# A cross-attention and expert layer on one core: attended values computed one pair later, behind the next scores

## The edit

- A(n-2) is issued in step n right behind S(n), from pair 2 on; it was A(n-1) behind K. In pair 7 and in pair 0 of groups 1 to 3, A(n-1) also follows at the old place, so that a group's values are complete at its end.
- For pairs 2 to 7 a_hi(n-2) moves on ScalarE behind exps(n), and a_lo(n-2) on VectorE behind the reciprocals of step n; before they stood ahead of exps(n) and of maxima(n). For pairs 0 and 1 they stay.
- The logits of the group before move ahead of the projections in their step.
- In pair 6, x_turned goes ahead of c_turned on both engines.
- The first mask is made by VectorE behind its first x_turned, no longer by ScalarE ahead of it.
- Three of the first product's 24 matmuls of `last_out` are done in step 30, six in step 31, and it uses `bank_q` in place of `bank_m`; a wait for the logits moves down to where `bank_m` is used again.

```diff
@@ VectorE
+                add_mask(0)
                 dve.wait_ge(s["biased"], 16)
...
-                    if n >= 2 and p >= 2:
-                        a_lo(n - 2)
                     maxima(n)
...
                     reciprocals(n, 1)
+                    if p >= 2:
+                        a_lo(n - 2)
...
                     if g + 1 < G and p == PAIRS - 2:
+                        x_turned(g + 1)
                         c_turned(g + 1)
-                        x_turned(g + 1)
@@ ScalarE
-                act.wait_ge(s["mask_in"], 16)
-                nc.scalar.activation(maskb[:, :, :], masku[:, :, :], ACT.Copy, scale=MASKED).then_inc(s["mb"], 1)
...
-                    if n >= 2:
+                    if n >= 2 and p < 2:
                         a_hi(n - 2)
...
                     exps(n)
+                    if p >= 2:
+                        a_hi(n - 2)
@@ TensorE
+                    if p >= 2:
+                        attend(n - 2)
                     if n:
                         transposes(n - 1)
+                    if g and p == z_pairs(g - 1)[2]:
+                        logits(g - 1)
...
-                    if n:
+                    if n == N - 2:
+                        last_out(0, 0, range(1))
+                    if n == N - 1:
+                        last_out(0, 0, range(1, 3))
+                    if p == PAIRS - 1 or g and p == 0:
                         attend(n - 1)
...
-                last_out(0, 0, range(3))
+                last_out(0, 0, range(3, 4))
                 transposes(N - 1)
-                last_out(0, 0, range(3, 6))
+                last_out(0, 0, range(4, 7))
                 attend(N - 1)
                 up(0)
-                last_out(0, 0, range(6, PAIRS))
+                last_out(0, 0, range(7, PAIRS))
```

More of the change, by code:

```diff
@@ L645, in add_mask @@
                 def add_mask(g):
-                    dve.wait_ge(s["sc"], g * PAIRS)
+                    if g:
+                        dve.wait_ge(s["sc"], g * PAIRS)
                     dve.wait_ge(s["mask_in"], 16 * (g + 1))
@@ L699, in residual @@
                     xa = xall[:, g * GT + 2 * h:g * GT + 2 * h + 2, :]
-                    nc.vector.tensor_tensor(xa, (bank_m, bank_o)[h][:, :].rearrange("p (t c) -> p t c", t=2), xa,
+                    nc.vector.tensor_tensor(xa, (bank_q if g == G - 1 else bank_m, bank_o)[h][:, :].rearrange("p (t c) -> p t c", t=2), xa,
                                             ALU.add).then_inc(s["x2"], 1)
@@ L1399, in project_out, with last_out @@
                         last.then_inc(s["wo_d"], 1)
+                def last_out(h, t, pairs):
+                    pe.wait_ge(s["q_s"], N)
+                    q = slice((2 * h + t) * P, (2 * h + t + 1) * P)
+                    for p in pairs:
+                        pe.wait_ge(s["a_lo"], (G - 1) * PAIRS + p + 1)
+                        last = three((bank_q, bank_o)[h][:, t * C:(t + 1) * C], lambda lo: (aT_lo if lo else aT_hi)[:, p, q],
+                                     lambda lo: cols(wo_lo if lo else wo_hi, C)[:, p, :], p == 0, p == PAIRS - 1)
+                    return last
                 def z_turn(g, k, bank):
@@ L1458, in _ @@
                         z_turn(g - 1, z_pairs(g - 1).index(p), bank_m)
-                    if g and p == z_pairs(g - 1)[2]:
-                        logits(g - 1)
-                    if n:
+                    if n == N - 2:
[3 more added lines that the diff above has]
+                    if p == PAIRS - 1 or g and p == 0:
                         attend(n - 1)
@@ L1559, in _ @@
                         pe.wait_ge(s["x2"], 2 * G)
+                        pe.wait_ge(s["lgc"], G - 1)
                         logits(G - 1)
```

## The program it belongs to

```
x = x + attention(layernorm(x), context, mask)      # 16 heads of 64, projections with biases
x = x + moe(layernorm(x))                            # 8 experts, the best 2 for each token, and a shared expert
scores  = q k / 8, masked context positions to -inf
weights = softmax(scores);  out = (weights v) Wo + bo
```

## Baseline

| what | us |
|---|---|
| three runs | 621.97, 622.94, 625.24 |
| median | 622.94 |
| the profiled execution, its time | 622.04 |
| its span, first to last instruction | 620.3 |
| attention loop, from the first scores to the last attended values | 12.8 to 271.4 |

### One profiled run, no edit

One profiled execution on the slowest core, in us unless ns is written; L12 is line 12 of the kernel. 1 busy time (PEld: TensorE's weight loads), 2 busy tenths in 40 slices (PEclk: granted clock), 3 DMA queues, 4 the chain that ended last, 5 costly groups with the idle time before them and its releaser, 6 DMA issues.

```text
span 620.3 us, 13232 instructions
## 1 busy us (share of the span) xinstructions
PE 601.4 (97%) x4688; PEld 533.2 (86%) x4688; DVE 362.4 (58%) x739; ACT 372.1 (60%) x1036; POOL 315.8 (51%) x309
## 2 busy tenths in 40 slices
PE   7999999999998999999999999999999999999996
PEld 6776797769775887678988999999999999999996
DVE  4677526762687337675798444656464646465632
ACT  5787518771578428756355465848484848484742
POOL 5967618874479529746170531126433544343333
PEclk9999999999999999999999999999999999999999
DMA  8301442355234543300224449996979897978442
GB/s 292 142 2 69 138 155 86 134 173 171 89 120 162 178 138 131 108 1 1 98 79 170 138 140 287 318 374 180 347 205 344 209 365 202 337 210 304 101 136 27
DMA packets 44082, 106.35 MB, mean 171 GB/s; under 512 B 6609, under 2 KB 15314, under 8 KB 38770
## 3 DMA queue, kind: packets, MB, share of 16 engines
q1 hardware_dynamic: 31154, 63.44, 31.1%
q10 hardware_dynamic: 5280, 32.30, 13.6%
q0 software_dynamic: 7584, 9.76, 8.0%
HBM read 80.24 MB, written 26.16 MB: 172 GB/s over the span
## 4 chain that ended last, share of the span: by engine, by line
PE 72%; ACT 8%; POOL 7%; DVE 5%; issue 4%; DMA 3%; POOLq 0%; SPq 0%; ACTq 0%; DVEq 0%
ACT pr L1107 6%; PE bank_s L298 4%; PE bank_t L299 4%; PE bank_t L300 4%; PE bank_t L298 4%; PE bank_s L299 4%; PE bank_s L300 4%; PE bank_s L1594 4%; PE bank_q L298 4%; PE bank_m L298 4%; PE bank_q L300 4%; PE bank_q L299 4%; PE bank_m L299 4%; PE bank_m L300 4%; PE bank_k L299 3%
## 5 line engine op out<-in xcount | busy, mean ns | idle before, releaser
L599 POOL DMA_INDIRECT out_dram<-yw,xs x39 | 64.5, 1653 | 120.4 <-DMA out_dram<-yw,xs 77.7
L1107 ACT ACTIVATE pr<-bank_s,nmax 128x120 f32<-128x120 f32 x256 | 88.2, 370 | 44.3 <-DVE nmax L677 44.1
L490 POOL TENSOR_TENSOR pr<-pr,rsum 128x480 f32<-128x480 f32 x64 | 63.5, 1000 | 66.0 <-DVE rsum L681 65.6
L1010 DVE TENSOR_TENSOR hh_lo<-hbT,hh_hi 128x512 fp32r<-128x512 f32 x78 | 53.7, 691 | 68.0 <-ACT hh_hi L1237 65.0
L1234 ACT ACTIVATE hbT<-bank_s,b_col 128x256 f32<-128x256 f32 (+1 forms) x120 | 42.5, 420 | 67.6 <-PE bank_s L1594 23.4
L577 POOL DMA_INDIRECT xs<-rows_d,sorted_i x39 | 47.2, 1210 | 63.5 <-issue 31.3
L1107 ACT ACTIVATION_READ_ACCUMULATOR pr<-bank_s,nmax 128x1 f32 x256 | 55.4, 217 | 0.0
L1237 ACT ACTIVATE hh_hi<-hbT 128x512 fp32r<-128x512 f32 x78 | 49.3, 632 | 2.5
L1087 ACT ACTIVATE qh<-bank_q,bias_t 128x512 f32<-128x512 f32 x32 | 22.6, 706 | 41.9 <-PE bank_q L300 41.9
L677 DVE TENSOR_REDUCE nmax<-bank_s 128x4 f32<-128x480 f32 x64 | 38.9, 649 | 7.8 <-PE bank_s L1356 7.2
L499 POOL TENSOR_TENSOR zg_lo<-praw,zg_hi 128x512 fp32r<-128x512 f32 x32 | 41.1, 1284 | 2.6
(11 more groups left out here) (367 smaller groups left out, 2131.5 us busy)
## 6 DMA issues: line engine op xcount, KB each, us to landing
praw<-in_w SPq DMA_DIRECT2D x32, 256.0 KB, 2.8
w2s<-zg_hi SPq DMA_DIRECT2D x32, 256.0 KB, 3.4
w2s<-zg_lo SPq DMA_DIRECT2D x32, 256.0 KB, 3.4
aT_hi<-w2s SPq DMA_DIRECT2D x32, 256.0 KB
aT_lo<-w2s SPq DMA_DIRECT2D x32, 256.0 KB
w2n_hi<-w2s ACTq DMA_DIRECT2D x6, 1024.0 KB
w2n_lo<-w2s ACTq DMA_DIRECT2D x6, 1024.0 KB
wq_raw<-in_w ACTq DMA_DIRECT2D x5, 1024.0 KB
```

The lines of the kernel that those rows point to most:

```text
L490: nc.gpsimd.tensor_tensor(pt, pt, rsum[:, n % 2, h, :].rearrange("p (t a) -> p t a", a=1).broadcast_to([P, GT, SK]), ALU.mult).then_inc(s[ ...
L599: nc.gpsimd.indirect_dma_start(out=out_f, out_offset=bass.IndirectOffsetOnAxis(ap=xs[:, q % XU, C:C + 1].bitcast(U32), axis=0), in_=yw[:, ...
L1010: nc.vector.tensor_tensor(hh_lo[:, n % 2, u, :], hbT[:, i % 4, :], hh_hi[:, n % 2, u, :].bitcast(F32), ALU.subtract).then_inc(s["hh_lo_s"], 1)
L1107: last = nc.scalar.activation(pr[:, n % 2, h, t, :], bank_s[h][:, t * SK:(t + 1) * SK], ACT.Exp, bias=nmax[st], accum_out=ssum[st])
```

## Measured

The edit cost 0.96% of the run time.

The changed kernel takes 629.19 us (median of 4 runs, 627.71 to 629.26); the kernel before 622.46 (median of 4, 621.54 to 625.24). The ratio is 1.0096 with a 95% interval of 1.0073 to 1.0119: slower by 0.7 to 1.2%. I had forecast 626.7, and slower.

What follows compares the result with a forecast made beforehand. TensorE is busy 97%, with idle time around the groups' ends, where another chain sets the pace. 1.6 + 1.0 + 1.0 + 0.4 = +4.0 on 622.04 gives 626.0, by the median 626.9; forecast 626.7, range 623.0 to 629.3.

Steps and rivals of the forecast that it cites:

- The catch-up's wait: At group 0's end, A(6) waits for a_lo(5) behind exps(7), starting at M(5) + 14.53; A(7) ends 1.88 later from M(5).
- M(5): M(n) is when step n's second reciprocal starts, after ScalarE's last exponential; M(5) was forecast 0.3 earlier (bounds 0 and 1.0).
- The four waits: TensorE waits ahead of bank_o, released by VectorE's aT_lo, in steps 7, 15, 23 and 31: 1.5 to 1.9 us each.
- The sum by groups: Time lost per group: group 0 +1.6, groups 1 and 2 +1.0 each, last group +0.4, together +4.0.
- M(9) to M(13): Stretch of steps 9 to 13, 25.47 before: gain 0.5, to near 25.0; shrinking by 2 or more would show the forecast wrong.
- the last group, +0.4: Steps 26 to 31 and the end: -1.0 in the steps, +1.6 at the catch-up, -0.2 from last_out and a wait.
- The catch-up's +1.6: End of the last group: A(31) starts at M(31) + 5.4 instead of 3.80, after A(30)'s wait for a_lo(29).
- rival 3: Plain steps: S to A and A to T cost 0.1 more a step than taken, 2.5 in all, 629.2; chance 0.12.
- The other edits cost nothing as long as their cover holds: Early logits, VectorE's first mask and x_turned ahead of c_turned cost 0; where cover fails, 0.4 to 0.7 per operation.
- The new neighbours: A right behind S and T right behind A in TensorE's queue: -0.7 to +0.7 in all, taken as 0.
- rival 2: Plain steps: fewer changes between kinds of matmul, -0.09 in 21 steps, -1.9 in all, 624.8; chance 0.16.
- Rival 1: TensorE's own queue sets the pace; the 4.1 of nine waits for pT is gained, 618.8; chance 0.10.

Runs made afterwards that it cites:

- between: Changed kernel, but in pair 7 a_hi(n-2) stands between the halves of exps(n) and a_lo(n-2) between the two reciprocals; 622.43 us, ratio 1.0006 to the kernel before.
- later: Changed kernel with the catch-up of groups 0 to 2 moved from pair 7 into pair 0 of the next group; 626.74 us, ratio 1.0069 to the kernel before.
- again: The changed kernel run once more, unaltered; 626.78, 628.92 and 628.86 us, ratio 1.0089 to the kernel before.
- last: Kernel before's order in groups 0 to 2 with x_turned first and VectorE's first mask; new order from pair 2 of the last group; 621.36 us, ratio 0.9977.
- swap: Kernel before with one edit, x_turned ahead of c_turned in pair 6 on both engines; 621.15 us, ratio 0.9971 to the kernel before.
- filled: Changed kernel with 13 idle transposes ahead of A(30) in step 31, where TensorE stood still; 627.42 us, ratio 1.0077 to the kernel before.

## Looking back

### Why the prediction was right, and where it was not

**The catch-up's wait: right, and nearly in its size.** I had A(6) at M(5) + 14.53; it started at 66.18 - 51.63 = 14.55. A(7) should end at M(5) + 21.24; it ended at 71.87 + 1.02 - 51.63 = 21.26. The four waits were to be 1.5 to 1.9; they were 1.65, 1.40, 1.37 and 1.72, two of them a little short of that. "between" shows that the late a_hi and a_lo of pair 7 are the cause, "later" that without the wait of A(6) S(8) would have waited nearly as long for k_out(8), which I had not listed among those who stand behind a_lo.

**The sum by groups.** Group 0 was to lose 1.6 and lost 1.82 (A(7)). The difference is the 0.3 that I had M(5) come earlier: it came 0.08 earlier, and M(0) to M(5) is no shorter than before (51.63 - 18.65 = 32.98, before 51.71 - 18.80 = 32.91). M(9) to M(13) came out at 121.13 - 96.08 = 25.05, 0.42 less than before where I had said 0.5. Groups 1 and 2 were to lose 1.0 each and lost 1.2 and 1.1.

**The mis-sized term: the last group, +0.4.** In the profiled execution this group lost 2.0: it came out at -1.07 + 3.12 - 0.05. The gain in the plain steps was right: M(25) to M(31) is 1.07 shorter, for my 1.0. The catch-up's +1.6 was in fact +3.12: 6.92 from M(31) to A(31) instead of 3.80. I had walked to M + 5.4; at full clock "again", "later" and "last" measure 5.33. The 1.6 on top is the stretch at half clock, a term that I did not have. The median includes it. The one profiled execution without it, in "again", took 626.78, where I had forecast 626.7; that the two agree so well is in part chance, since its front, with M(0) at 18.38, is the shortest of all here. From M(0) to A(31) it is 256.3 - 251.6 = 4.7 slower than before, for my 4.2 up to there. The measured time lies outside the 625.0 to 628.4 that I gave the forecast by itself. It fell inside the whole range because that reached up to rival 3, whose mechanism was not at work: that is luck.

**A wrong step, and a reason put in the wrong place.** "The other edits cost nothing as long as their cover holds" is wrong in the other direction for the old order, where the swap gains 1.2 by itself. In the changed kernel this gain doesn't show: `cT_lo` takes as long there as before, and M(6) to M(7) is 64.70 - 57.48 = 7.22, where it was 65.19 - 58.04 = 7.15:

```profile
65.19 0.18 DVE L681 RECIPROCAL rsum<-ssum 128x4 f32<-128x4 f32 x1 [0.81 <-ACT pr L1107]
```

So my walk, which had `cT_lo` and both xT_lo at 2.39 as before, met the trace (61.07 - 58.73 = 2.34). exps(7) does end sooner, as I had it: M(5) to M(7) is 64.70 - 51.63 = 13.07 for 65.19 - 51.71 = 13.48. But I had put that down to the a_lo that no longer stands between cT_lo and the maxima of step 7, and that a_lo only stands ahead of xT_lo now. All of it comes one step earlier: M(5) to M(6) is 57.48 - 51.63 = 5.85 for 6.33, where the maxima no longer stand behind an a_lo that waits 1.49 for its a_hi. Set against the kernel that has the swap and the old order, the new order costs groups 0 to 2 not 4.3 (216.7 - 212.4, the first six columns) but 5.6 (216.7 - 211.1); the difference is the swap's gain, which the new order doesn't have. No run takes the swap out of the changed kernel, and none tries its other two edits alone, the logits ahead of the projections and the first part of `last_out` in steps 30 and 31; "last" has both and loses nothing by them that shows.

**The new neighbours.** I took 0 for them, between -0.7 and +0.7. A plain step that waits for nothing is now 50.87 - 45.27 = 5.60 from mask to mask in group 0, where it was 5.69:

```profile
45.27 0.58 PE L1351 MATMUL bank_s<-maskb,identb 128*128 128x480 bf16 x2
...
50.87 0.38 PE L1351 MATMUL bank_s<-maskb,identb 128*128 128x480 bf16 x1
```

So rival 2 had the right size for a step, 0.09, and rival 3 falls. It won little, since nine steps now wait for the exponentials, 4.4 in all; I had named four such waits (S(2), S(10), S(18), S(26), 0.35 to 0.41 each) and missed the longest, 1.00 at S(7). The rule of the Trainium skill that I had weighed (TensorEngine Tiling (Array Packing), Key Properties: a change of the tiling mode drains the TensorE) fits this 0.09: three changes in a step instead of four.

**Rival 1** said that the 4.1 of waits for `pT` would be gained. They did go, but 4.4 of waits for the exponentials came in their place, so the time didn't follow: in groups 0 to 2 the exponentials and the copies set the pace. That M(9) to M(13) shrank by 0.42, and not by 2 or more, was the sign that I had named for this.

**The last 0.9** of the profiled distance, the idle time at 494.60, was in no term, and it stays open. At the same place the idle time was 0.16 in "filled" and 1.24 in "again", with no releaser in the trace, and those kernels don't differ there. I don't count it to the change.

### What to carry to other kernels

Moving a consumer to where its wait is over pays only if that wait sets the pace; here the exponentials and the copies set it in groups 0 to 2, and the operation left over had to be caught up at each group's end, ahead of everything that is queued there. When an operation is moved behind a long one, list all that stands behind it in every queue (here A through the bank and S through k_out), and look for a place in the middle of the long one. Edits that "cost nothing" should be walked, and run, by themselves as well: one here gains in the old order what it doesn't in the new, and only its own run shows against which kernel the main edit has to be judged.

### What the hardware did that I had not expected

TensorE's granted clock, 1.00 through the whole attention loop before, went to 0.50 for 3.4 us some 1.6 us after the end of a standstill of 1.72 (also after one of 1.66, and 1.2 after one of 1.75), and at other times did not after 1.73 and 1.74. Here each such stretch cost 1.6 us. An instruction of VectorE with two SBUF tiles as inputs, `cT_lo`, took between 0.65 and 1.38 us in steps 6, 14 and 22 of the kernel before, "swap" and the changed kernel, and ended each time 0.51 to 0.54 behind the GpSimd instruction that was running when it started; where GpSimd's next one, `zg_lo`, started while `cT_lo` ran (step 6 of "swap"), it took 1.61 instead of the 1.27 above.
